# Decoder layer: softmax exponentials per head on ScalarE, with the query norm as scale and the sum from the accumulator

### What does this kernel compute?

```python
# x: (4, 256, 256), ctx: (4, 64, 128); three sub-layers, each followed by a layer norm
x = _layernorm(x + mamba_and_moe(x, ...))       # selective scan, then 8 experts, top 2
x = _layernorm(x + xattn(x, ctx, ...))
x = _layernorm(x + fp8_ffn(x, ...))             # gate, up and down, 704 wide

def xattn(hidden_states, encoder_hidden_states, Wq, Wk, Wv, Wo, gq, gk):   # 16 heads of 128, 64 keys
    q = (hidden_states @ Wq).reshape(B, Sq, H, D)
    k = (encoder_hidden_states @ Wk).reshape(B, Skv, H, D)
    v = (encoder_hidden_states @ Wv).reshape(B, Skv, H, D)
    q = rmsnorm(q, gq)
    k = rmsnorm(k, gk)
    scores = jnp.einsum('bqhd,bkhd->bhqk', q, k) * scale
    attn = jax.nn.softmax(scores, axis=-1)
    out = jnp.einsum('bhqk,bkhd->bqhd', attn, v).reshape(B, Sq, H * D)
    return out @ Wo
```

### What was edited?

`scale_scores` is gone, and so is the sum in `softmax`. `exponential` now issues sixteen instructions, one for each head of 64 columns, on the scores less their maximum: the head's column of the query norm is the activation's scale, and the accumulator writes the head's sum. It waits for the subtraction and for GpSimd's norm itself. GpSimd's wait for a free norm buffer goes to the exponential's semaphore. The place of each `exponential(t)` in ScalarE's list is as before.

```diff
@@ -490,7 +490,7 @@
             def query_rstd(t):
                 pool.wait_ge(s["q_eps"], t + 1)
                 if t >= 2:
-                    pool.wait_ge(s["s_shifted"], t - 1)
+                    pool.wait_ge(s["s_exp"], t - 1)
                 pool.tensor_tensor(q_rs[:, t % 2, :], q_ms[:, t % 2, :], neg_half[:, 0:HEADS], ALU.pow).then_inc(s["q_rstd"], 1)
 
             def tile_rstd(t):
@@ -853,8 +853,12 @@
                     ins.then_inc(s["q_squared"], 1)
 
             def exponential(t):
-                act.wait_ge(s["s_shifted"], t + 1)
-                nc.scalar.activation(shift[:, t % 2, :, :], shift[:, t % 2, :, :], ACT.Exp).then_inc(s["s_exp"], 1)
+                act.wait_ge(s["s_taken"], t + 1)
+                act.wait_ge(s["q_rstd"], t + 1)
+                for hd in range(HEADS):
+                    ins = nc.scalar.activation(shift[:, t % 2, hd, :], shift[:, t % 2, hd, :], ACT.Exp, scale=q_rs[:, t % 2, hd:hd + 1],
+                                               accum_out=total_e[:, t % 2, hd:hd + 1])
+                ins.then_inc(s["s_exp"], 1)
 
             def take_transposed_probs(t, half):
                 if t >= 2:
@@ -1454,11 +1458,6 @@
                 link(nc.vector.tensor_reduce(top[:, t % 2, :], scores, axis=AX.X, op=ALU.max))
                 nc.vector.tensor_tensor(shift[:, t % 2, :, :], scores, over(top, t), ALU.subtract).then_inc(s["s_taken"], 1)
 
-            def scale_scores(t):
-                dve.wait_ge(s["s_taken"], t + 1)
-                dve.wait_ge(s["q_rstd"], t + 1)
-                nc.vector.tensor_tensor(shift[:, t % 2, :, :], shift[:, t % 2, :, :], over(q_rs, t), ALU.mult).then_inc(s["s_shifted"], 1)
-
             def add_epsilon(t):
                 dve.wait_ge(s["q_squared"], 4 * t + 4)
                 nc.vector.tensor_scalar(q_ms[:, t % 2, :], q_ms[:, t % 2, :], 1e-5, None, ALU.add).then_inc(s["q_eps"], 1)
@@ -1466,7 +1465,6 @@
             def softmax(t):
 
                 dve.wait_ge(s["s_exp"], t + 1)
-                link(nc.vector.tensor_reduce(total_e[:, t % 2, :], shift[:, t % 2, :, :], axis=AX.X, op=ALU.add))
                 link(nc.vector.reciprocal(total_e[:, t % 2, :], total_e[:, t % 2, :]))
                 if t >= 2:
                     dve.wait_ge(s["pT_psum"], 2 * t - 2)
@@ -1546,18 +1544,15 @@
             add_epsilon(0)
             dve.wait_ge(s["spread_done"], 5)
             take_result_half(1)
-            scale_scores(0)
             softmax(0)
             add_epsilon(1)
             take_scores(1)
-            scale_scores(1)
             add_attention(0)
             scale_of_tokens(0)
             softmax(1)
             round_tokens(0)
             add_epsilon(2)
             take_scores(2)
-            scale_scores(2)
             take_gate(0)
             take_up(0)
             softmax(2)
@@ -1568,7 +1563,6 @@
             add_epsilon(3)
             round_tokens(1)
             take_scores(3)
-            scale_scores(3)
             take_gate(1)
             take_up(1)
             add_attention(2)
...
```

More of the change, by code:

```diff
@@ L223, in build @@
             k_ms masked k_rstd k_normed x1T_psum x1T_done q_psum q_squared q_eps q_rstd s_psum s_taken
-            s_shifted s_exp s_soft pT_psum pT_done attn_psum attn_taken eps4 rstd_x2 ld_idx ld_late gathered_w0
+            s_exp s_soft pT_psum pT_done attn_psum attn_taken eps4 rstd_x2 ld_idx ld_late gathered_w0
             gathered_w1 iota_done counted spread_psum spread_done quantised wT_psum wT_done x_scaled x_size_ready x_quant
@@ L1582, in _ @@
             take_scores(5)
-            scale_scores(4)
             add_result(0)
@@ L1595, in _ @@
             take_scores(6)
-            scale_scores(5)
             take_gate(3)
@@ L1609, in _ @@
             take_up(4)
-            scale_scores(6)
             add_attention(5)
@@ L1618, in _ @@
             add_result(3)
-            scale_scores(7)
             take_gate(5)
```

### What does the profiler show before the change?

The page is one execution under the profiler, slowest core; times in us unless marked ns, Lnnn a source line. Parts: engine busy times, 40 slices in busy tenths (PEclk is TensorE's granted clock), DMA queues, the critical chain, the costliest instruction groups (busy, mean ns, idle before and its releaser), DMA issues.

```text
span 659.0 us, 10821 instructions
## 1 busy us (share of the span) xinstructions
PE 586.5 (89%) x3597; PEld 452.4 (69%) x3597; DVE 468.2 (71%) x771; ACT 398.0 (60%) x876; POOL 292.4 (44%) x230
## 2 busy tenths in 40 slices
PE   4999679788888787899999999999999999999783
PEld 2553578676787776688898889889864555655441
DVE  6989899999999963844435542444483788999975
ACT  4689899999899953643214231321456566668533
POOL 6030189999899985222422233233212332233301
PEclk9999799999999998999999999999999999999988
DMA  7000461111111115254234432221340000000001
GB/s 275 2 0 13 169 277 51 50 63 48 49 53 61 33 33 191 73 216 151 78 131 160 146 117 104 85 103 31 95 190 0 1 0 0 1 1 0 1 0 64
DMA packets 18191, 51.42 MB, mean 78 GB/s; under 512 B 3778, under 2 KB 9539, under 8 KB 16484
## 3 DMA queue, kind: packets, MB, share of 16 engines
q1 hardware_dynamic: 15172, 41.43, 17.4%
q0 software_dynamic: 2688, 7.34, 3.6%
q10 hardware_dynamic: 288, 2.10, 0.8%
HBM read 45.95 MB, written 4.92 MB: 77 GB/s over the span
## 4 chain that ended last, share of the span: by engine, by line
PE 61%; ACT 19%; DVE 9%; issue 6%; POOL 2%; DMA 2%; POOLq 0%; DVEq 0%; ACTq 0%
PE ps L2046 14%; ACT arena L638 10%; PE ps L2054 8%; PE ps L2119 8%; ACT arena L649 7%; PE ps L2108 4%; PE ps L2140 4%; PE ps L1894 2%; PE ps L2069 2%; PE ps L1695 2%; DVE arena L1246 2%; PE ps L1704 2%; POOL arena L422 2%; PE ps L2155 1%; PE ps L1716 1%
## 5 line engine op out<-in xcount | busy, mean ns | idle before, releaser
L422 POOL TENSOR_TENSOR arena<-arena 128x1024 f32<-128x1024 f32 x64 | 151.0, 2374 | 41.3 <-DVE arena L1246 39.7
L1246 DVE TENSOR_TENSOR_SCAN arena<-arena,ps 128x1024 f32<-128x1024 f32 x64 | 146.1, 2286 | 13.1 <-POOL arena L422 8.7
L2046 PEld LDWEIGHTS ps<-arena 128*128 128x128 f32 x924 | 106.1, 192 | 5.7 <-issue 4.6
L2046 PE MATMUL ps<-arena 128*128 128x128 f32 x924 | 107.4, 276 | 1.3 <-issue 0.7
L1850 PE MATMUL ps<-ident,arena 128*128 128x128 f32 x512 | 69.9, 281 | 29.2 <-ACT arena L649 21.6
L819 ACT ACTIVATE arena<-ps 128x256 f32<-128x256 f32 x63 | 24.1, 383 | 107.3 <-PE ps L2046 107.3
L638 ACT ACTIVATE arena<-arena,a_neg 128x510 f32<-128x510 f32 x128 | 84.9, 714 | 2.8 <-DVE arena L1246 2.8
L649 ACT ACTIVATE arena<-arena,b_tok 128x512 f32<-128x512 f32 x128 | 84.7, 714 | 0.0
L1850 PEld LDWEIGHTS ps<-ident,arena 128*128 128x128 f32 x512 | 56.5, 143 | 40.8 <-ACT arena L649 36.8
L1863 PE MATMUL ps<-ident,arena 128*128 128x128 f32 x512 | 66.8, 273 | 0.5 <-DVE arena L1255 0.5
L1863 PEld LDWEIGHTS ps<-ident,arena 128*128 128x128 f32 x512 | 57.9, 140 | 1.2 <-DVE arena L1255 1.2
(11 more groups left out here) (294 smaller groups left out, 1005.0 us busy)
## 6 DMA issues: line engine op xcount, KB each, us to landing
arena<-in_w_moe SPq DMA_DIRECT2D x8, 2176.0 KB, 8.9
arena<-c_dram SPq DMA_DIRECT2D x32, 256.0 KB, 3.1
arena<-in_w_o ACTq DMA_DIRECT2D x1, 2048.0 KB, 8.5
arena<-in_w_qT SPq DMA_DIRECT2D x1, 2048.0 KB, 10.0
arena<-moe_out SPq DMA_DIRECT2D x8, 256.0 KB, 4.6
arena<-in_w_q SPq DMA_DIRECT2D x1, 2048.0 KB, 10.1
x<-in_x SPq DMA_DIRECT2D x2, 512.0 KB, 4.4
arena<-in_w_in SPq DMA_DIRECT2D x2, 512.0 KB, 5.8
```

The lines of the kernel that those rows point to most:

```text
L422: pool.tensor_tensor(in_chunks(hC[:, unit % 2, :]), in_chunks(h[:, unit % 2, :]), c_bc[:, m % C_BUFS, :].unsqueeze(1).to_broadcast([P, 2, ...
L1246: nc.vector.tensor_tensor_scan(h[:, k, :], dA[:, k, :], ps[:, 2 * k:2 * k + 2, :].rearrange("p a b -> p (a b)"), 0.0, ALU.mult, ALU.add).t ...
L2046: ins = nc.tensor.matmul(ps[:, bank, c * P:(c + 1) * P], w13[:, k, chunk * P:(chunk + 1) * P], xT[:, k, :], start=(k == 0), stop=(k == KD ...
```

### What were the times without the change?

| | |
|---|---|
| time, median of 3 runs | 662.32 us (661.01 to 663.04) |
| the profiled execution's own time | 660.79 us |
| its span in the profile | 659.0 us |
| TensorE matmul busy | 586.5 us (89%) |
| VectorE busy | 468.2 us (71%) |
| ScalarE busy | 398.0 us (60%) |
| GpSimd busy | 292.4 us (44%) |
| chain of waits by engine | PE 61%, ACT 19%, DVE 9%, issue 6%, POOL 2%, DMA 2% |

### Faster or slower?

New time over old: 1.0322, so slower.

The changed kernel takes 683.01 us (681.83 to 684.35) against 661.66 us (660.09 to 663.04) for the kernel before, eight runs each: ratio 1.0322, 95% interval 1.0306 to 1.0338. It is 21.35 us slower. The profiled spans are 682.0 and 659.0 us.

What follows compares the result with a forecast made beforehand. The prediction took TensorE to bound the attention and feed-forward stage. Stalls of 10.6 us less some 3.5 us given back by VectorE's dropped passes and earlier starts made +7, so 669.3 us, range 663.5 to 678.

Steps and rivals of the forecast that it cites:

- TensorE bounds the stage, and the change moves work onto an engine ahead of it in line: Attention and feed-forward stage: TensorE busy in all 20 of each 20 us up to 600 us; ScalarE gets more work.
- 30 us more on ScalarE in all: ScalarE's sixteen exponentials per tile: 0.30 us a head, 4.8 us a tile, 3.7 us more than one exponential.
- The stalls that TensorE would see: Waits of TensorE behind the longer exponentials, from tile 0's softmax to the last silu: 10.6 us in all.
- softmax of tile 0 late for its transposes: Tile 0: exponential ends near 510.6, softmax near 512.3, transposes had started at 510.05; a stall of 2 us.
- behind the exponential of tile 1: Tile 1: the longer exponential should hide in slack, no stall.
- behind that of tile 2: Tile 2: queries wait for squares queued behind the exponential, 1 us.
- behind that of tile 3: Tile 3: the longer exponential should hide in slack, no stall.
- behind that of tile 4: Tile 4: queries wait for squares queued behind the exponential, 2 us.
- behind that of tile 5: Near tile 5: a stall of 2 us, as its delay holds back the next tokens.
- tiles 6 and 7 and the end: Tile 6's exponential delays the last squares; tile 7's is released near 614.4, the silu behind it comes 3.6 us later.
- VectorE's two passes give back 3.5 us: Scaling and sum dropped from VectorE, on the chain up to 614.5, and earlier starts give back some 3.5 us.
- The strongest way to the other side: Heads pipeline at 0.2 us, gaps absorb them, VectorE's shorter tail chain wins 3 us: 659.5 us; faster by over 0.3%: 0.11.

### Why the direction was right and the size was not

**The main cause.** Sixteen exponentials over 64 columns with scale and accumulator hold ScalarE 0.334 us each, 5.35 us for a tile, instead of 1.06. What stands behind them in ScalarE's list (the squares that free the query banks, the silu, the copies of transposed values) reaches TensorE late, and TensorE bounds this stage: it had been busy in all of every 20 us from 480 to 600. With one exponential in their place and all else as changed (the norm and the sum left out of the computation) the kernel took 663.2 us, the time of the kernel before (ratio 0.9986, 0.9964 to 1.0008). With that same kernel and ScalarE held 4.3 us longer per tile by plain copies it took 682.4 us, where the changed kernel takes 683.0. Occupation of ScalarE reproduces the loss, without the per-head form and its accumulator.

**TensorE bounds the stage, and the change moves work onto an engine ahead of it in line: right.** The forecast of 30 us more on ScalarE in all came out as 34, since a head takes 0.334 us and not the 0.30 I had estimated. This is the small part of the error.

**The stalls that TensorE would see, 10.6 us, less 3.5 given back, so 7.1 net: the step that failed.** By the starts of TensorE's steps the changed kernel falls 21.1 us behind. Each row holds what was lost up to the next step compared, the slower clock and what VectorE's relief gives back included:

| where | stall predicted | lag gained |
|---|---|---|
| softmax of tile 0 late for its transposes | 2 | 3.7 |
| behind the exponential of tile 1 | 0 | 1.7 |
| behind that of tile 2 | 1 | 2.0 |
| behind that of tile 3 | 0 | 0.0 |
| behind that of tile 4 | 2 | 2.9 |
| behind that of tile 5 | 2 | 4.8 |
| tiles 6 and 7 and the end | 3.6 | 6.0 |

The places were nearly all named (1.0 of the 1.7 us behind tile 1's exponential is the slow clock that tile 0's stall left). The sizes were wrong for two reasons.

First, TensorE's idle time grew by 13.5 us, where 7.1 were forecast net. I priced each exponential alone, as if the list had its old slack back by the next one. On ScalarE it had not: between the values of tile 5 and those of tile 6, TensorE waited 1.80 us for late squares and then 2.48 us for the late copy of the hidden values, where the kernel before had one long wait, 2.02 us for that copy. The loss is not proportional to the time held: with the exponential split into sixteen with accumulator and VectorE as before, 2.8 us more per tile, it was 1.8%; with plain copies ahead of the exponential and VectorE as before, 4.3 us more per tile, it was 4.1%. So the last 1.5 us per tile, 12 us over eight tiles, cost 2.3 points, some 15 us.

Second, TensorE's lower clock had no term in the sum, and the same matmuls took 7.6 us longer (146.67 us for 139.07, at a mean granted clock of 0.95 for 0.99). The wait of 2.76 us ahead of tile 0's transposes was followed by a granted clock of 0.50, the lower of the two levels (1.2 GHz), from 516 to 518 us, and the next transposes and queries took 1.75 us longer than at the upper level (1.82 for 1.04 and 2.85 for 1.88). The Trainium skill, "TensorE: Matmul & The Clock Gate", section "Part 1: The HAM clock gate (the "warmup" mystery)", has the clock fall to 1.2 GHz behind idle time; this trace agrees. It did not fall behind every wait: behind one of 2.64 us, at 584 us, it stayed at 1.00, and behind one of 1.98 us, at 610 us, it fell and was 0.50 from 612 to 614 us. Of the 7.6 us, 2.1 lie in eight filler matmuls that the kernel issues only to keep TensorE busy (5.70 us for 3.60), and just behind these the kernel before waited 1.9 us in any case. No run took the clock away alone, so what the kernel would gain at the upper level throughout is not shown.

**VectorE's two passes give back 3.5 us: wrong in both settings.** I took the 1.2 us passes off the chain of waits of the old kernel. With them dropped and one exponential kept (norm and sum left out), the time was 0.9986 of the old (0.9964 to 1.0008), so the gain can't be told from zero and 3.5 us lie outside. Where ScalarE was crowded the relief was worth more than I gave it: with four copies ahead of each exponential the kernel took 682.4 us without the passes and 688.7 with them, 6.3 us. So in the changed kernel the relief hid part of the damage: 4.3 us more per tile on ScalarE costs some 27 us (4.1%) with VectorE's work as it was, against the 10.6 forecast.

**The strongest way to the other side, heads at 0.2 us absorbed by the gaps and 3 us won at the end: wrong in each part.** Even without a scale column a head takes 0.240 us, which is 2.8 us more per tile, and TensorE saw it. ScalarE's idle time (it was busy for 11 to 16 of each 20 us up to 620 us) was no free room: much of it is time in which ScalarE waits for a piece that TensorE will soon need back, and work put there delays that piece.

**A theory of mine that fell.** The largest new waits of one kind were queries waiting for squares (7.4 us, none before), so putting squares ahead of five exponentials should have taken 6 to 13 us back. With the same instructions in that order the kernel took 694.3 us, some 10 more. Waits for squares fell from 7.4 to 0.7 us, and waits for the copy of the hidden values rose from 7.9 to 15.3. Each exponential came later, and the copy behind it too. No other order was tried, so a better one may exist.

### What carries over to other kernels?

Before replacing one wide ScalarE instruction by many narrow ones, multiply the start-to-start time of a narrow one by their number, and ask what stands behind them in the same list that the bounding engine waits for; a share of busy time of 55 to 80% does not mean that there is room. Work taken off an engine that does not bound the stage (here 2.4 us per tile of VectorE) was worth nothing measurable by itself and 6.3 us once ScalarE was crowded, and it did not pay for the time put on the engine that feeds the bound. Stalls in a bound pipeline add up from tile to tile and cost more than their length where the clock falls behind them: price several tiles in a row, not one.

### What did the runs show of the hardware?

Three forms of one ScalarE instruction ran here, an exponential over 64 columns in SBUF, 128 of each: the changed kernel has both an accumulator and a scale column, and one variant of it or of the kernel before has one of the two. The time from start to start is the busy time of the group divided by its count (30.7, 31.4 and 42.8 us by 128):

| form | mean duration | start to start |
|---|---|---|
| accumulator, no scale column | 245 ns | 240 ns |
| scale column, no accumulator | 342 ns | 245 ns |
| both | 343 ns | 334 ns |

Beside an accumulator, the scale column makes an instruction 0.1 us longer (343 for 245 ns). Without an accumulator the next instruction starts 97 ns before the end of the one before and hides this; with one the overlap is 5 and 9 ns, and the 0.09 us are paid in full, 11.4 us over 128 heads. Why the accumulator ends the overlap no run shows, and no run had the form with neither.

So the mean duration does not give the price: 343 ns with both and 342 ns with the scale column alone look the same.

The width costs little. From 0.240 us for 64 columns with accumulator to 1.057 us for 1,024 without, I estimate (1.057 - 0.240)/960 = 0.00085 us for a column, so some 0.19 us of each narrow one does not depend on its width. Sixteen pieces held ScalarE for 3.84 to 5.35 us where one instruction took 1.06. The Trainium skill, "Advanced Engine Details and Errata", section "The Read-Write Bubble", tells of a bubble between instructions of ScalarE and VectorE and asks for large tiles of 512 or 1024 elements; on that advice these runs agree.
